# A fused attention and mixture-of-experts kernel: the output projection moves from the head of the following step to the tail of its own step, into another PSUM bank

## The edit

The projection gets the stage FINISH: it is done in the step of its own batch's onT, behind m11, in the bank `misc`, which q/k, v, the transposes and the shifts use. VectorE, behind m11, first ends the norm of the batch before (`last`) and then adds and measures this batch (`add_and_measure`); the pieces of the experts' weights (`low_piece`) come behind that, in the step in which ScalarE copies them. The waits on semaphores are renumbered to fit.

```diff
         USES = [
-            ("maxA", "m0", MAXIMA), ("maxB", "m1", MAXIMA), ("head", "proj", LAST),
+            ("maxA", "m0", MAXIMA), ("maxB", "m1", MAXIMA),
             ("misc", "qk", PROJECT),
             ("head", "o1", FINISH), ("maxA", "m2", MAXIMA), ("maxB", "m3", MAXIMA),
...
-            ("wide0", "s4", SOFT), ("maxB", "m11", MAXIMA), ("wide1", "s5", SOFT),
+            ("wide0", "s4", SOFT), ("maxB", "m11", MAXIMA), ("misc", "proj", FINISH), ("wide1", "s5", SOFT),
             ("head", "o0", SOFT), ("misc", "shift", MAXIMA),
         ]
-        LAST_AFTER, SUM_AFTER, SEND_AFTER = "shift", "s0", ("m0", "m0")
+        LAST_AFTER, SUM_AFTER, SEND_AFTER = "m11", "s0", ("m0", "m0")
...
-                if has(s, LAST):
-                    made(pool, s, "proj")
+                if has(s - 1, FINISH):
+                    made(pool, s - 1, "proj")
                 pool.tensor_tensor(xpb[:, :, :], xn_all[:, bass.ds(b * QT, QT), :],
...
             def add_and_measure(s):
-                b = s - LAST
+                b = s - FINISH
                 ps, empty = full(dve, s, "proj")
                 dve.wait_ge(xpb_ready, b * 1 + 1)
-                dve.wait_ge(y2_ready, b * QT + 1)
+                if has(s, LAST):
+                    dve.wait_ge(y2_ready, (s - LAST) * QT + (QT + 1))
...
                     elif what == "proj":
-                        for i in pieces(s - 1) if isinstance(s, int) else ():
+                        add_and_measure(s)
+                        for i in pieces(s) if isinstance(s, int) else ():
                             low_piece(i)
-                        add_and_measure(s)
...
                 def project_out():
-                    made(pe, s - 1, "onT")
+                    made(pe, s, "onT")
                     ps, fill_ = room(pe, s, "proj")
```

## The computation

```python
xn = layernorm(x)                                   # x: 32 batches of 256 tokens of 128
# attention on xn: 16 heads of 8, causal
q, k, v = split(xn @ w_qkv)
attn = softmax(q @ k.T / sqrt(8), causal)
out  = attn @ v
y    = out @ w_proj + b_proj + xn                   # the output projection and the residual
att  = layernorm(y) * gamma + beta
# mixture of experts on xn: the two best of 8 experts per token, 128 -> 512 -> 128
ffn  = sum over the chosen experts of p * (gelu(xn @ W1 + b1) @ W2 + b2)
result = x + att + ffn
```

## The kernel as it stood

| | before |
|---|---|
| time, median of 3 runs (lowest to highest) | 837.65 us (835.06 to 838.79) |
| the profiled execution: its own time, its span | 838.32 us, 836.6 us |
| busy over the span: TensorE (PE), VectorE (DVE) | 698.7 us (84%), 653.4 us (78%) |
| busy over the span: ScalarE (ACT), GpSimd (POOL) | 544.8 us (65%), 557.4 us (67%) |
| TensorE busy, 150 to 300 us and 300 to 460 us | 143.49 and 148.46 us, granted clock 1.00 |
| VectorE busy, 150 to 300 us and 300 to 460 us | 128.61 and 134.04 us |
| VectorE behind one projection: add, statistics, aggregation, epsilon | 0.41, 0.49, 0.25, 0.17 us |
| transfers into q_diag from qk_rows, issue to landing (median) | 1.8 us |

### Profiler output for the unedited kernel

One profiled execution on the slowest core, in us unless ns is written; L12 is line 12 of the kernel. 1 busy time (PEld: TensorE's weight loads), 2 busy tenths in 40 slices (PEclk: granted clock), 3 DMA queues, 4 the chain that ended last, 5 costly groups with the idle time before them and its releaser, 6 DMA issues.

```text
span 836.6 us, 25028 instructions
## 1 busy us (share of the span) xinstructions
PE 698.7 (84%) x7876; PEld 518.2 (62%) x7878; DVE 653.4 (78%) x1550; ACT 544.8 (65%) x1107; POOL 557.4 (67%) x611
## 2 busy tenths in 40 slices
PE   2766989999999999999988878659999999999800
PEld 1543556666666666666656555338988889888700
DVE  5877978888978787878888887637878888888644
ACT  4812646666666666666756656538989999999700
POOL 8521758888877777777887786616766677667700
PEclk9987989999999999999999999869999999999955
DMA  9691323232322232223243333102222222222189
GB/s 271 230 312 59 94 68 100 89 102 89 101 90 100 91 100 91 99 92 107 84 148 120 111 107 93 28 14 73 87 83 80 86 87 82 86 77 90 49 277 333
DMA packets 113313, 93.66 MB, mean 112 GB/s; under 512 B 16618, under 2 KB 97650, under 8 KB 113268
## 3 DMA queue, kind: packets, MB, share of 16 engines
q1 hardware_dynamic: 95508, 70.26, 26.9%
q0 software_dynamic: 8704, 18.17, 6.1%
q10 hardware_dynamic: 9056, 4.66, 1.9%
HBM read 43.85 MB, written 48.93 MB: 111 GB/s over the span
## 4 chain that ended last, share of the span: by engine, by line
PE 60%; DVE 11%; ACT 7%; issue 7%; DMA 6%; POOL 6%; SPq 2%; ACTq 0%; POOLq 0%; DVEq 0%
PE wide L1323 11%; PE bank_head L1212 9%; PE bank_head L1314 5%; PE bank_maxB L1314 5%; PE wide L1177 5%; PE bank_maxA L1191 5%; DVE shift L966 4%; DMA xn_rows<-parts_dram 3%; PE bank_maxB L1191 3%; PE bank_maxA L1195 3%; PE wide L1181 3%; PE bank_misc L1237 3%; DMA pieces_f<-in_w 3%; POOL probs L601 2%; PE bank_maxB L1195 2%
## 5 line engine op out<-in xcount | busy, mean ns | idle before, releaser
L653 POOL DMA_INDIRECT parts_dram<-o_T,dest x144 | 161.3, 1120 | 75.9 <-issue 48.5
L601 POOL TENSOR_SCALAR_AFFINE_SELECT probs<-probs 128x512 f32<-128x512 f32 (+1 forms) x192 | 152.3, 805 | 83.1 <-ACT probs L687 81.0
L687 ACT ACTIVATE probs<-wide 128x1024 f32<-128x1024 f32 x192 | 185.4, 1023 | 31.1 <-PE wide L1177 18.9
L966 DVE TENSOR_REDUCE shift<-bank_maxA 128x2 f32<-128x512 f32 (+1 forms) x192 | 132.3, 689 | 52.4 <-PE bank_maxA L1195 48.7
L592 POOL DMA_INDIRECT x_slots<-xn_rows,slot_i x128 | 131.3, 1026 | 38.9 <-issue 37.5
L966 DVE TENSOR_REDUCE shift<-bank_maxB 128x2 f32<-128x512 f32 (+1 forms) x192 | 131.6, 685 | 5.4 <-PE bank_maxB L1195 1.3
L731 ACT ACTIVATE probs<-wide,b_all 128x256 f32<-128x256 f32 x288 | 121.5, 478 | 16.6 <-PE wide L1323 10.9
L1212 PE MATMUL bank_head<-probs,v_aug 128*32 128x256 f32 (+1 forms) x2048 | 99.6, 336 | 27.5 <-DVE x L992 22.9
L1323 PE MATMUL wide<-xgT_raw,xnT 128*128 128x256 f16 x864 | 109.3, 277 | 6.5 <-DVE xgT_raw L1073 6.5
L1212 PEld LDWEIGHTS bank_head<-probs,v_aug 128*32 128x32 f32 x2048 | 60.3, 112 | 72.3 <-issue 35.0
L1056 DVE TENSOR_TENSOR probs<-probs 128x512 f16<-128x512 f32 x144 | 99.7, 693 | 5.5 <-ACT probs L737 1.1
(11 more groups left out here) (178 smaller groups left out, 1253.3 us busy)
## 6 DMA issues: line engine op xcount, KB each, us to landing
qk_rows<-split SPq DMA_DIRECT2D x32, 512.0 KB, 3.0
x_slots<-fill SPq DMA_DIRECT2D x16, 598.5 KB, 7.8
fill<-x_slots SPq DMA_DIRECT2D x72, 133.0 KB
q_diag<-qk_rows SPq DMA_DIRECT2D x256, 32.0 KB, 1.8
k_cat<-qk_rows SPq DMA_DIRECT2D x64, 128.0 KB, 2.1
xn_rows<-parts_dram SPq DMA_DIRECT2D x8, 1024.0 KB, 11.7
x_all<-in_x SPq DMA_DIRECT2D x8, 512.0 KB, 7.5
pieces_f<-in_w SPq DMA_DIRECT2D x8, 512.0 KB, 4.0
```

The costliest lines, as they stand in the source:

```text
L601: pool.affine_select(out=part, in_=part, compare_op=ALU.is_ge, fill=0.0, base=0, pattern=[[0, n], [1, P]], channel_multiplier=-1).then_inc ...
L653: pool.indirect_dma_start(out=parts_dram, out_offset=bass.IndirectOffsetOnAxis(ap=dest[:, of, t:t + 1].bitcast(U32), axis=0), in_=y[:, of ...
L687: act.activation(probs[:, u, :], ps[:, :], ACT.Exp, scale=SCALE).then_inc(empty, 1)
L966: V.tensor_reduce(dst, ps[:, :].rearrange("p (j k) -> p j k", j=nh), axis=AX.X, op=ALU.max, negate=True).then_inc(empty, 1)
```

## Timing with the edit

Run time stayed within half a per cent, down by 0.49%.

| | before | after |
|---|---|---|
| time, median (lowest to highest), 20 runs each | 836.49 us (833.59 to 841.78) | 832.58 us (829.05 to 836.14) |
| ratio to before, 95% interval | | 0.9951 (0.9933 to 0.9968) |
| span of the profiled execution | 836.6 us | 831.2 us |

A forecast was written before the change was run, and what follows sets the result against it. TensorE was taken to set the pace (busy 292 of 310 us). From 837.7 us, 22 for the wait ahead of o1 was subtracted and 7 for score 0's shift waits added: about 823 us, range 813 to 835.

The forecast's parts named there:

- The change takes away the wait ahead of o1: Step's head, TensorE: o1 no longer waits for VectorE to empty the projection's shared bank; at most 22.3 us gained.
- The shift transpose now waits for the add as well: Step's tail: the transpose also waits for VectorE's add, but sum o0 ahead, as long as o1's 1.51 us, should cover it.
- Score 0 may wait 0.25 us a step for the shifts: Transpose to score 0: 4.9 us remain, transfers need 4.8 to 5.3; estimated 0.25 us over 28 steps, 7 us lost.
- The way to the other side: Transpose 0.5 us late behind norm and add, score 0 waits 0.5 us more, in each of 28 steps: 843 us; slower 0.09.

## Afterwards

### Why the prediction was wrong

The time fell as forecast, but by 0.5% (836.49 to 832.58 us) where 15 us of 837.7 were forecast. The main cause: the change does take away TensorE's wait for the projection's bank, 22.3 us, but that time becomes shorter steps only where VectorE and ScalarE can follow, and in 16 of the 27 steps measured they could not. In eleven undisturbed steps a step fell from 13.98 to 13.33 us. In nine steps that work on the experts' weights it stayed at 15.4 to 15.6 us on average, and in seven steps, in three of which GpSimd also adds beta, it rose from 13.98 to 14.51 us.

- *The change takes away the wait ahead of o1, at most 22.3 us.* Right as a wait: none is left. In the sum the bound was taken as the gain, and that failed. 11.1 of the 22.3 us lie in the nine steps with weight pieces, where ScalarE waits for a piece's transfer and the exponentials stand behind that copy; only 4.0 us lie in the eleven quiet steps, which gained 7.1 us because TensorE's other waits went too (it is now busy for 146.5 of their 146.7 us). With TensorE ahead sooner, ScalarE's wait for pieces rose from 6.9 to 16.4 us and TensorE's wait for exponentials from 3.9 to 11.5 us. Behind the longest of these, 2.5 us in the last of the nine steps, its granted clock was 0.50 (the lower level, 1.2 GHz) from 515 to 517 us, and TensorE was busy for 14.3 us in a step that had kept it busy for 12.9 before. With the pieces loaded one step earlier the changed kernel took 821.9 us, ratio 0.983; the kernel before with the same edit took 830.5 us, ratio 0.992. Even so these nine steps took 133.5 and 133.4 us in the two kernels, so there the change itself gained nothing: in the changed kernel TensorE then waited 6.5 us for the add behind the norm and 5.4 us for late masks. Only with early loads and the add in front of the norm did the nine steps fall to 127.6 us.

- *The shift transpose now waits for the add as well, but the sum o0 ahead of it should cover that.* This is the step that failed by its mechanism. It was read from a quiet step, in which the norm ahead of the add takes 0.6 us. In nine steps the norm meets GpSimd's masks and takes up to 3.7 us; the transpose then waits up to 1.7 us, 8.2 us in all, and the steps take up to 16 us instead of 13.3. The stall was there before the change (2.5 us at 162 us) and cost nothing, since only idle time of VectorE stood behind it. With four additions of 2.4 us on GpSimd left out (half of the batches then lack beta), the masks kept pauses, the seven steps fell from 101.6 to 93.3 us, and the changed kernel to a ratio of 0.988; the kernel before did not change without them (0.9998). In the three slow steps among the seven TensorE waited 4.4 us for the add and 2.0 us for the masks themselves, and both waits went with the additions; no run separates the two. The Trainium skill, "SBUF — State Buffer", section "Who interferes with whom", says that a VectorE instruction with two SBUF inputs contends with a GpSimd instruction that reads SBUF, and that one with at most one SBUF input, outside the modes that use two ports, does not. The trace agrees: the norm (x2 and gamma from SBUF) took 3.27 us beside the masks, while beside masks too the reductions from PSUM kept 0.69 us and the add, with one input in PSUM, 0.42 us.

- *Score 0 may wait 0.25 us a step for the shifts, 7 us in all.* Too large: 3.0 us in three waits, none in a quiet step. The transpose came 5.0 us ahead of score 0 there, and that was enough for the transfers, for which 4.8 to 5.3 us had been worked out.

- *The way to the other side*, a transpose that comes late behind norm and add, was the right mechanism, but at 0.5 us in all steps it was mis-sized: it strikes nine of them, with up to 1.7 us.

Put together from the steps: 2.4 us gained at the start, 7.1 in the quiet steps, 0.8 at the end, 3.7 and 1.2 lost, which is the 5.4 us between the two profiled spans. What stays open: when the additions of beta were left out, the nine steps grew by a further 6.7 us, of which 4.4 are TensorE's busy time at a lower granted clock behind longer waits for the exponentials (15.5 us instead of 11.5); why these waits grew was not tried. Nor was it tried what the kernel would gain if the norm met no mask at all.

### What to carry to other kernels

A wait that goes is worth what the next waits leave of it: before the sum is made, look at a step of each kind in the pipeline (with weight loads, with extra work on another engine), not at one quiet step, and ask which transfer or engine was only just in time. When work is moved behind an instruction that nothing waited for, its worst duration can enter the critical path, not only its median: here 0.35 us was the median of the norm's instruction and 3.4 us its maximum, in the trace after (2.3 us in the trace before, so it could have been read there). A stall beside another engine's work isn't repaired by a new order unless the new place has a pause in that work; with the add moved ahead of the norm, the stall turned up in every quiet step and the kernel took 842.4 us.

### What the runs showed of the hardware

One two-input instruction of VectorE can stall behind a whole run of GpSimd instructions, not one. The shortest, median and longest duration (ns) of the norm's two instructions at 393 us in the kernel after, and the timeline there:

```profile
L1009 DVE SCALAR_TENSOR_TENSOR y<-x,mv,gamma_bc x2: 340/1894/3448, 393.1 to 396.4; 128x128 f32<-128x128 f32 x2
```

```profile
392.49 3.88 POOL L601 TENSOR_SCALAR_AFFINE_SELECT probs<-probs 128x512 f32<-128x512 f32 x5
393.07 3.71 DVE L1009 SCALAR_TENSOR_TENSOR y<-x,mv,gamma_bc 128x128 f32<-128x128 f32 x2
```

Five masks run from 392.49 to 396.37 us; the first norm instruction starts at 393.07, takes 3448 ns and so ends only behind the fifth mask, and the second takes 340 ns. A small operation with one tensor as its input takes longer too: the addition of epsilon on 128x2 takes 0.17 us in each quiet step before and 0.56 us after, where the last mask runs beside it (why it waits, no run shows). After, then before:

```profile
L1002 DVE TENSOR_SCALAR mv<-mv x11: 562/565/566, 235.2 to 368.5; 128x2 f32<-128x2 f32 x11
```

```profile
L1001 DVE TENSOR_SCALAR mv<-mv x11: 168/169/171, 236.8 to 376.9; 128x2 f32<-128x2 f32 x11
```

An idle time of TensorE can cost a second time, in its clock. In the changed kernel without the four additions of beta it stood idle for 2.56 us ahead of a score; its granted clock, 1.00 until then, was 0.50 (the lower of its two levels, 1.2 GHz) from 414 to 417 us, and two matmuls of a score in that time took 1.06 us, where they take 0.60 at full clock:

```profile
412.49 0.61 PE L1180 MATMUL wide<-q_diag,k_cat 128*128 128x512 f16 x2 [2.56 <-ACT probs L685]
414.93 1.06 PE L1176 MATMUL wide<-q_diag,k_cat 128*128 128x512 f16 x2
```
